# Running edge counts in a graph kernel: opened on PE by an identity product and copied out by ACT, with the ranking's totals added on DVE and wider slabs

## The chip, the cores and the metric

One core of a Trainium2 chip runs the whole program. The metric is the device time of one launch in microseconds (us), taken as the median of several runs. PE is TensorE, DVE VectorE, ACT ScalarE, POOL GpSimd and SP SyncE.

## What is computed

A graph of 3125 nodes with 64 features and 100,000 edges (source, destination, 32 edge features) goes through four blocks, each followed by a residual and a layer norm. The edges come sorted by destination.

```python
# block 1: three of these (2, 2 and 1 heads)
alpha = sum(q[dst] * (k[src] + e), -1) / sqrt(C);  a = exp(alpha - segment_max(alpha, dst)[dst])
out = segment_sum(a / (segment_sum(a, dst)[dst] + 1e-16) * (v[src] + e), dst) + x @ Ws + bs
# blocks 2 and 3: five graph attention layers with self loops, and one without
logit = leaky_relu(al[src] + ar[dst]);  alpha = segment_softmax(logit, dst)
out = segment_sum(alpha[:, None] * h[src], dst) + b
# block 4: attention with 8 heads, grouped by source
```

Blocks 2 and 3 depend on an edge only through its two nodes, so the kernel works them as dense layers over a matrix that says how many edges go from each source to each destination. That matrix of counts is made along the way in block 1.

## The kernel before, in words

The program is a row of phases with a barrier between them; within a phase each engine runs its own list in order and waits on semaphores.

**Ranking** (`sort_edges`). The 782 columns of 128 edges are given a place in a table of edge records. For each column `c`, PE spreads the node numbers (`ps_row`, L361), turns a one-hot of them (`ps_lo`, L365), looks up the first free slots (`ps_look`, L372) in `taken`, and then adds the column to the totals: an identity product of `taken` opens `ps_taken` (L374) and a one-hot product closes it (L375). ACT copies `ps_taken` back to `taken` (L386). DVE compares (`same`, L495) and picks (`found`, L502), and between columns it runs two longer blocks for each batch of 23 columns: the next batch's one-hots (`hots`, L429 and L431), and after the last column of a batch a part of the ranking by source. POOL scatters 23 columns of records per batch (L333), once DVE has staged them.

**Three convolutions** (`attend_rows`). Each takes 240 groups of 512 edge places (4 for each of 128 partitions). The code is a software pipeline: `body(i)` does step 0 of group `i`, step 1 of `i-1`, step 2 of `i-2` and step 3 of `i-3`, on each engine in its own order. The names that matter here:

- `ps_cand`/`ps_max` (in the bank `ps_top`), `ps_q` and `ps_turn`: small float32 products and transposes of steps 2, 1 and 0 on PE.
- `count` (L1100): products of the destination one-hot (`hot16`) with four source one-hots (`hot_src`) into `ps_count`, as wide as the third of the sources that this convolution counts: 1000, 1000 and 1200 columns in pieces of 500 or 400.
- `snap` (L1226): DVE adds `ps_count` to the running total of the group before, kept in a ring of four, and SP writes each to the table `totals` in DRAM.
- `ps_sum` (L1134) gets the weighted values; `wval` (L1220) is what DVE makes for it out of ACT's exponent (L1195); `sums` (L1290) is the running sum, `diff` (L1296) the logits less the maximum.
- ACT makes the last source one-hots itself: `distance` is a square (L1181, L1183), then a Relu (L1188).

The end of a body on DVE is `sums` and `diff`; PE's next body begins with a transpose that waits for `diff` of the group before:

```python
                    if on(2):
                        g = i - 2
                        pe.wait_ge(s["top_ready"], g + 1)
                        if past(g, 1):
                            pe.wait_ge(s["diff_ready"], g)
```

**Slabs** (`turn_counts`). For each of 25 blocks of 128 sources, SP loads a slab of `totals` (1.6 MB in pieces of 512 bytes), DVE turns running totals into counts by a subtraction, PE transposes, ACT copies, DVE marks the absent edges, and SP writes 1.6 MB of counts and 0.8 MB of marks. The dense layers and block 4 follow; the change does not touch their instructions.

## Time and profile before

| | us |
|---|---|
| median of 3 runs | 10781.56 (10781.29 to 10831.29) |
| profiled execution, its own time | 10786.22 |
| its span in the trace | 10784.4 |
| PE busy | 7439.2 (69%) |
| DVE busy | 7596.1 (70%) |
| ACT busy | 4922.1 (46%) |
| POOL busy | 6404.2 (59%) |

The profiled execution's time is 1.8 us above its span. The ranking loop runs from about 215 to 1414 us of the span, the three convolutions from 1486 to 6801, the slabs from 6864 to 7352. Shares of busy time are averages over phases that are limited by different things, so the table says which engine is much used, not which one sets the time of a phase.

### The profile page before, as it was taken

The page shows a single profiled execution, that of the slowest core. Times are in us where ns is not written, and L with a number is a line of the kernel's source. Part 1 is how long each engine was busy: PE and PEld are TensorE (multiplying, and loading weights), DVE is VectorE, ACT ScalarE, POOL GpSimd, SP SyncE. Part 2 cuts the span into 40 slices and gives each one's busy share as a digit, 9 for nine tenths or more (in the row PEclk, how much of TensorE's full clock was granted, in tenths as well). Part 3 has the DMA queues.
Part 4 walks back from the last instruction along what each step waited for, and adds up shares of the span by engine and source line. Part 5 has one row for each costly group of instructions (what it writes and reads, how often), then busy time and mean ns, then how long its engine had stood idle before and what let it go on. Part 6 is the DMA issues. An engine that isn't in the chain of part 4 may idle for free. (4 is left out here: it accounts for less than half of the span.)

```text
span 10784.4 us, 171981 instructions
## 1 busy us (share of the span) xinstructions
PE 7439.2 (69%) x36752; PEld 5186.1 (48%) x36752; DVE 7596.1 (70%) x21413; ACT 4922.1 (46%) x10085; POOL 6404.2 (59%) x5433
## 2 busy tenths in 40 slices
PE   2999967777756777775777777223466544699996
PEld 2777744444434444443555554222122122399996
DVE  6555557777747777774777777326888988767775
ACT  0333336666635666663666666212223222344553
POOL 0677745555535555553555554525888987566774
PEclk9999999999968999986888888656788877756665
DMA  2111124555564545574455557565554654322234
GB/s 93 24 25 25 23 78 136 136 136 136 134 82 125 136 136 136 136 122 85 140 142 140 142 140 128 144 209 210 181 199 178 218 179 174 125 60 61 64 64 40
DMA packets 1703323, 1305.91 MB, mean 121 GB/s; under 512 B 1393202, under 2 KB 1501442, under 8 KB 1678530
## 3 DMA queue, kind: packets, MB, share of 16 engines
q1 hardware_dynamic: 1497858, 1025.41, 31.5%
q0 software_dynamic: 173568, 269.81, 14.0%
q10 hardware_dynamic: 31680, 8.12, 0.3%
q8 instruction: 96, 1.57, 0.1%
q14 instruction: 121, 0.99, 0.0%
HBM read 767.45 MB, written 535.24 MB: 121 GB/s over the span
## 5 line engine op out<-in xcount | busy, mean ns | idle before, releaser
L1079 POOL DMA_INDIRECT got<-table_conv,rec x2880 | 2809.7, 976 | 2209.1 <-issue 1780.3
L1399 POOL DMA_INDIRECT edges_by_src<-held_meta,held_place x782 | 1798.8, 2300 | 654.2 <-DMA held_place<-held_slots 418.0
L1100 PE MATMUL ps_count<-hot_src,hot 128*128 128x500 f16 (+1 forms) x6720 | 1856.4, 413 | 161.6 <-DVE snap L1226 134.5
L1134 PE MATMUL ps_sum<-wval,hot 128*128 128x66 f32 (+1 forms) x5760 | 876.7, 300 | 600.9 <-DVE wval L1220 600.7
L1188 ACT ACTIVATE hot_src<-distance,ones 128x1500 f16<-128x1500 f32 (+1 forms) x720 | 1172.9, 1629 | 25.1
L333 POOL DMA_INDIRECT edges_by_dst<-send,slots x782 | 832.2, 1064 | 581.0 <-DVE send L513 353.1
L703 POOL DMA_INDIRECT got<-table_heads,rec x880 | 865.4, 983 | 511.0 <-issue 241.2
L1134 PEld LDWEIGHTS ps_sum<-wval,hot 128*128 128x128 f32 x5760 | 778.4, 210 | 756.0 <-DVE wval L1220 544.1
L1220 DVE TENSOR_TENSOR wval<-wval,pairs 128x256 f32<-128x256 f32 x720 | 311.1, 432 | 1100.7 <-ACT wval L1195 1098.0
L1100 PEld LDWEIGHTS ps_count<-hot_src,hot 128*128 128x128 f16 x6720 | 719.3, 121 | 722.9 <-issue 450.0
L1561 PE MATMUL ps_dense<-pair,table_nodes 128*65 128x512 f32 (+1 forms) x2100 | 850.5, 558 | 251.0 <-DVE pair L1653 251.0
L1226 DVE TENSOR_TENSOR snap<-snap,ps_count 128x1000 f32<-128x1000 f32 (+1 forms) x720 | 904.0, 1255 | 84.7 <-DMA edge_totals<-snap 82.5
L1205 DVE TENSOR_SCALAR hot_src<-column,rec 128x1000 f16<-128x1000 f16 (+3 forms) x2160 | 952.3, 446 | 0.0
L1176 ACT ACTIVATE ex<-ex_in 128x2 f32<-128x2 f32 (+1 forms) x720 | 146.3, 203 | 1668.0 <-DVE ex_in L1265 1663.3
L1181 ACT ACTIVATE distance<-column,rec 128x1000 f32<-128x1000 f16 (+1 forms) x720 | 841.4, 1169 | 0.0
L1587 ACT ACTIVATE pair<-pair,al 128x3200 f32<-128x3200 f32 x150 | 444.3, 2962 | 591.9 <-DVE pair L1640 591.9
L1561 PEld LDWEIGHTS ps_dense<-pair,table_nodes 128*65 128x65 f32 x2100 | 281.1, 139 | 820.4 <-issue 611.5
L1111 PE MATMUL ps_top<-ident,top 128*128 128x128 f32 x1200 | 291.9, 311 | 503.2 <-DVE diff L1296 483.2
L1640 DVE SCALAR_TENSOR_TENSOR pair<-u_row,al,v_row 128x3200 f32<-128x3200 f32 x150 | 531.0, 3543 | 7.4 <-PE ps_dense L1561 7.2
L1111 PEld LDWEIGHTS ps_top<-ident,top 128*128 128x128 f32 x1200 | 144.7, 149 | 795.6 <-DVE top L1281 554.1
L1653 DVE SCALAR_TENSOR_TENSOR pair<-pair,count 128x3200 f32<-128x3200 f32 x150 | 521.9, 3482 | 0.9
L1612 DVE SCALAR_TENSOR_TENSOR v_row<-pair,al,v_row 128x3200 f32<-128x3200 bf16 x144 | 511.4, 3551 | 15.1
(282 smaller groups left out, 17170.8 us busy)
## 6 DMA issues: line engine op xcount, KB each, us to landing
edge_totals<-snap SPq DMA_DIRECT2D x480, 500.0 KB
count<-edge_counts SPq DMA_DIRECT2D x150, 1600.0 KB
edge_totals<-snap SPq DMA_DIRECT2D x240, 600.0 KB
pair<-edges_absent SPq DMA_DIRECT2D x150, 800.0 KB
attr<-edges_by_dst SPq DMA_DIRECT2D x720, 64.0 KB
got<-table_conv,rec POOLq DMA_INDIRECT x2880
pair<-edge_totals SPq DMA_DIRECT2D x25, 1600.0 KB
edge_counts<-count SPq DMA_DIRECT2D x25, 1600.0 KB
```

Source lines behind the costliest of these rows:

```text
L333: pool.indirect_dma_start(records_dst, bass.IndirectOffsetOnAxis(ap=slots[0][0:part, at:at + 1], axis=0), send[0:part, n % 3, c, :], None) ...
L703: pool.indirect_dma_start(got[:, slot, t, :], None, table, bass.IndirectOffsetOnAxis(ap=rec[:, slot, t, 0:1].bitcast(I32), axis=0),).then_ ...
L1079: pool.indirect_dma_start(got[:, slot, t, :], None, table, bass.IndirectOffsetOnAxis(ap=rec[:, slot, t, 0:1].bitcast(I32), axis=0),).then_ ...
L1100: m = pe.matmul(ps_count[:, n, 0:size], hot16[:, sl, :], hot_src[:, sl % 2, t, at:at + size], start=t == 0, stop=t == G - 1)
L1134: m = pe.matmul(ps_sum[:, 0:VW], hot[:, sl, :], wval[:, sl % 2, t, :, :].rearrange("p h c -> p (h c)"), start=t == 0, stop=t == G - 1)
L1181: act.activation(distance[:, half:half + width], column[:, :], ACT.Square, scale=-1.0, bias=rec[:, sl, G - 1, 3:4]).then_inc(s["distance_r ...
L1188: act.activation(hot_src[:, sl % 2, G - 2:G, :].rearrange("p t s -> p (t s)")[:, width - half:2 * width], distance[:, :], ACT.Relu, scale= ...
L1205: return dve.tensor_scalar(hot_src[:, one % 2, t, 0:upto], column[:, 0:upto], rec[:, one, t, 3:4], None, ALU.is_equal)
L1226: dve.tensor_tensor(snap[:, three, :].rearrange("p (n c) -> p n c", n=banks), snap[:, (three - 1) % RING, :].rearrange("p (n c) -> p n c", ...
L1399: pool.indirect_dma_start(self.table, bass.IndirectOffsetOnAxis(ap=self.place[0:part, c:c + 1], axis=0), self.meta[0:part, c, :], None).th ...
L1561: m = pe.matmul(dn.ps[0:D + 1, c, 0:n], st.table[:, b, 0:D + 1], dn.pair[:, b % SLOTS, 512 * c:512 * c + n], start=b == 0, stop=b == NB - 1)
L1640: dve.scalar_tensor_tensor(dn.pair[:, b % SLOTS, :], dn.u[:, :], dn.al8[:, b:b + 1], dn.v[:, :], ALU.add, ALU.max).then_inc(paired, 1)
```

## The change

**Convolutions.** The running total is no longer added by DVE. PE opens each group's `ps_count` with a float32 identity product of the last `snap` (`carry`, L1098), adds the counts on top of it, and ACT copies the whole of `ps_count` to the next `snap` (L1174). In PE's body the counts now stand ahead of `ps_sum`. ACT makes one source one-hot alone (width 1000 or 1200, before one and a half), and its Square and Relu now stand ahead of the exponent of the running maximum. DVE makes three full one-hots (before two and a half), and its `wval` has moved from the front of its body to a place behind `raw`.

**Ranking.** The identity product and ACT's copy are gone; DVE adds `ps_taken` to `taken`.

**Slabs.** Two blocks' slabs come in one load of 3.2 MB, in pieces of 1 KB. The tiles are cut from one larger one for it.

```diff
 # sort_edges, PE and DVE
-                        pe.matmul(ps_taken[:, 0:NB], st.ident[:, :], taken[:, (c - 1) % 2, :], start=True, stop=False)
-                        pe.matmul(ps_taken[:, 0:NB], hot_lo[:, n % 2, j, :], hot_hi[:, n % 2, j, :], start=False,
+                        pe.matmul(ps_taken[:, 0:NB], hot_lo[:, n % 2, j, :], hot_hi[:, n % 2, j, :], start=True,
                                   stop=True).then_inc(updated, 1)
...
-                    act.wait_ge(updated, c + 1)
-                    act.activation(taken[:, c % 2, :], ps_taken[:, 0:NB], ACT.Identity).then_inc(snapped, 1)
...
                     if c >= 1:
                         n, j = divmod(c - 1, SC)
+                        dve.wait_ge(updated, c)
+                        if c >= 2:
+                            dve.wait_ge(looked, c - 1)
+                        dve.wait_ge(snapped, c)
+                        dve.tensor_tensor(taken[:, c % 2, :], taken[:, (c - 1) % 2, :], ps_taken[:, 0:NB],
+                                          ALU.add).then_inc(snapped, 1)
 # attend_rows, PE
+                def carry(i, slot):
+                    for n, (at, size) in enumerate(pieces):
+                        pe.matmul(ps_count[:, n, 0:size], st.ident[:, :], snap[:, (slot - 3) % RING, at:at + size],
+                                  start=True, stop=False)
...
+                    if on(2):
+                        g, sl = i - 2, (slot - 2) % RING
+                        pe.wait_ge(s["hot16_ready"], g + 1)
+                        pe.wait_ge(s["src_ready"], g + 1)
+                        pe.wait_ge(s["snapped"], g + 1)
+                        carry(i, slot)
+                        count(i, slot, range(0, 2))
+                        pe.wait_ge(s["run_max_ready"], g + 1)
+                        pe.matmul(ps_max, turned[:, sl, 0, :], run_max[:, sl % 2, :], start=True, stop=True).then_inc(s["maxed"], 1)
+                        pe.wait_ge(s["last_src_ready"], g + 1)
+                        count(i, slot, range(2, G)).then_inc(s["counted"], 1)
                     if on(3):
                         g, sl = i - 3, (slot - 3) % RING
                         pe.wait_ge(s["weighted"], g + 1)
...
 # attend_rows, ACT
                     if on(3):
                         g, sl = i - 3, (slot - 3) % RING
+                        act.wait_ge(s["counted"], g + 1)
+                        if past(g, RING):
+                            act.wait_ge(s["counts_kept"], 16 * g - 16 * (RING - 1))
+                        act.activation(snap[:, sl, :].rearrange("p (n c) -> p n c", n=banks), ps_count[:, 0:banks, 0:each],
+                                       ACT.Identity).then_inc(s["snapped"], 1)
...
 # attend_rows, DVE
-                        dve.wait_ge(s["counted"], g + 1)
-                        dve.wait_ge(s["snapped"], g + 1)
-                        dve.tensor_tensor(snap[:, three, :].rearrange("p (n c) -> p n c", n=banks),
-                                          snap[:, (three - 1) % RING, :].rearrange("p (n c) -> p n c", n=banks),
-                                          ps_count[:, 0:banks, 0:each], ALU.add).then_inc(s["snapped"], 1)
...
 # turn_counts, SP
-                    if b >= 2:
-                        sp.wait_ge(stepped, 2 * (b - 1))
-                    sp.dma_start(slab[b % 2], by_source[:, :, b * P:(b + 1) * P]).then_inc(slab_in[b % 2], 16)
+                    if b % 2 == 0:
+                        n, wide = b // 2, min(2 * P, NS - b * P)
+                        if n >= 2:
+                            sp.wait_ge(stepped, 2 * (b - 2))
+                        sp.dma_start(slab[n % 2][:, :, 0:wide], by_source[:, :, b * P:b * P + wide]).then_inc(slab_in[n % 2], 16)
```

One body of PE in the first convolution before the change. The names are tiles, output left of the arrow; L1100 are the counts.

```order
L1111 MATMUL ps_top<-ident,top 128x128 x2
L1119 MATMUL ps_q<-node_q,turned 128x64
L1120 MATMUL ps_q<-w_edge,turned 128x256
L1126 MATMUL ps_turn<-ident,hot 128x128
L1127 MATMUL ps_turn<-ident,attr 128x128
L1134 MATMUL ps_sum<-wval,hot 128x66 x4
L1100 MATMUL ps_count<-hot_src,hot_20306 128x500 x4
L1145 MATMUL ps_top<-run_max,turned 128x2
L1100 MATMUL ps_count<-hot_src,hot_20306 128x500 x4
```

The same body after the change, with the identity product L1098 in it (L1105 are the counts, L1150 is `ps_sum`).

```order
L1116 MATMUL ps_top<-ident,top 128x128 x2
L1123 ISA
L1124 MATMUL ps_q<-node_q,turned 128x64
L1125 MATMUL ps_q<-w_edge,turned 128x256
L1128 REGISTER_ALU
L1131 MATMUL ps_turn<-ident,hot 128x128
L1132 MATMUL ps_turn<-ident,attr 128x128
L1098 MATMUL ps_count<-snap,ident 128x500 x2
L1105 MATMUL ps_count<-hot_src,hot_21084 128x500 x4
L1141 MATMUL ps_top<-run_max,turned 128x2
L1105 MATMUL ps_count<-hot_src,hot_21084 128x500 x4
L1150 MATMUL ps_sum<-wval,hot 128x66 x4
```

The identity product and the counts stand ahead of `ps_sum`, which is now the last work of PE's body, ahead of the next body's `ps_top`.

One body of ACT in the first convolution before the change.

```order
L1160 ACTIVATE turned<-ps_turn 128x256
L1162 ACTIVATE away<-ps_turn,big 128x128
L1171 ACTIVATE old<-sums,ex 128x33 x2
L1176 ACTIVATE ex<-ex_in 128x2
L1181 ACTIVATE distance<-column,rec 128x1000
L1183 ACTIVATE distance<-column,rec 128x500
L1187 ISA
L1188 ACTIVATE hot_src<-distance,ones 128x1500
L1195 ACTIVATE wval<-diff 128x8
```

The same body of ACT after it, L1174 being the copy of the counts.

```order
L1165 ACTIVATE turned<-ps_turn 128x256
L1167 ACTIVATE away<-ps_turn,big 128x128
L1173 ISA
L1174 ACTIVATE snap<-ps_count 128x1000
L1181 ACTIVATE old<-sums,ex 128x33 x2
L1187 ACTIVATE distance<-column,rec 128x1000
L1192 ACTIVATE hot_src<-distance,ones 128x1000
L1197 ACTIVATE ex<-ex_in 128x2
L1201 ACTIVATE wval<-diff 128x8
```

The copy stands behind `turned` and `away`, which wait for PE's `ps_turn` of the same body; the second Square (L1183) is gone and the exponent of the maximum (L1176 before, L1197 after) follows the Relu.

## Rows read from the trace of the kernel before

**Rows 1.** Windows: us, busy PE, PEld, DVE, ACT, POOL, granted clock, DMA share, GB/s.

```profile
1510.00:3140.00 1630.00, 1218.21 (x6162) 750.02 (x6162) 1252.82 (x4741) 1052.41 (x2133) 917.61 (x944) 0.91 0.56 132
5050.00:6790.00 1740.00, 1312.01 (x6886) 886.17 (x6886) 1282.75 (x4279) 1127.88 (x1898) 925.58 (x946) 0.86 0.55 138
7900.00:7940.00 40.00, 32.31 (x82) 10.67 (x81) 40.00 (x12) 16.98 (x6) 36.34 (x13) 1.00 0.66 234
```

**Rows 2.** Tile snap, convolution one: ns least/median/most, first and last start.

```profile
L1226 DVE TENSOR_TENSOR snap<-snap,ps_count x240: 1180/1182/1197, 1505.6 to 3146.6; 128x1000 f32<-128x1000 f32 x120
```

**Rows 3.** Tile snap in convolution three.

```profile
L1226 DVE TENSOR_TENSOR snap<-snap,ps_count x240: 1395/1397/1405, 5048.7 to 6794.6; 128x1200 f32<-128x1200 f32 x120
```

**Rows 4.** Timeline of one group, convolution one: start, duration, engine, idle before.

```profile
2204.20 0.15 DVE L1296 TENSOR_TENSOR diff<-logit,ps_top 128x8 f32<-128x8 f32 x1
...
2204.50 0.41 PE L1111 MATMUL ps_top<-ident,top 128*128 128x128 f32 x2 [1.02 <-DVE diff L1296]
2204.53 1.54 ACT L1188 ACTIVATE hot_src<-distance,ones 128x1500 f16<-128x1500 f32 x1
...
2205.62 0.27 PE L1127 MATMUL ps_turn<-ident,attr 128*128 128x128 f32 x1
...
2206.08 0.36 ACT L1160 ACTIVATE turned<-ps_turn 128x256 f32<-128x256 f32 x1
...
2206.21 0.43 DVE L1220 TENSOR_TENSOR wval<-wval,pairs 128x256 f32<-128x256 f32 x1 [1.49 <-ACT wval L1195]
2206.35 0.36 ACT L1162 ACTIVATE away<-ps_turn,big 128x128 f32<-128x128 f32 x1
...
2206.70 1.11 PE L1134 MATMUL ps_sum<-wval,hot 128*128 128x66 f32 x8 [0.81 <-DVE wval L1220]
...
2207.90 1.01 PE L1100 MATMUL ps_count<-hot_src,hot 128*128 128x500 f16 x4
...
2208.96 0.38 PE L1145 MATMUL ps_top<-run_max,turned 128*128 128x2 f32 x2
...
2209.21 1.01 PE L1100 MATMUL ps_count<-hot_src,hot 128*128 128x500 f16 x4
...
2210.80 0.21 DVE L1290 TENSOR_TENSOR sums<-ps_sum,old 128x66 f32<-128x66 f32 x1
2210.94 0.15 DVE L1296 TENSOR_TENSOR diff<-logit,ps_top 128x8 f32<-128x8 f32 x1
```

**Rows 5.** Groups by form: busy us, mean ns, idle before and its releasers.

```profile
L333 POOL DMA_INDIRECT edges_by_dst<-send,slots x782 | 832.2, 1064 | 581.0 <-DVE send L513 353.1 <-issue 227.9
...
L1463 ACT ACTIVATE count<-ps_dense 128x512 f32<-128x512 f32 x150 | 87.1, 598 | 403.7 <-PE ps_dense L1453 403.0
```

**Rows 6.** Timeline, full clock: one block of the dense layers' float32 products.

```profile
7909.50 5.58 PE L1561 MATMUL ps_dense<-pair,table_nodes 128*65 128x512 f32 x14 [1.28 <-DVE pair L1653]
```

**Rows 7.** Timeline of ranking: first scatter, a DVE block, a column on PE.

```profile
249.41 1.15 POOL L333 DMA_INDIRECT edges_by_dst<-send,slots  x1 [248.16 <-DVE send L513]
...
888.91 3.27 DVE L429 TENSOR_TENSOR hot_lo<-iota,lo 128x2944 f16<-128x2944 f16 x1
...
901.27 0.45 PE L361 MATMUL ps_row<-ident,node 128*128 128x128 f32 x1
...
902.18 0.60 PE L374 MATMUL ps_taken<-taken,ident 128*128 128x25 f32 x2
...
902.65 0.45 PE L361 MATMUL ps_row<-ident,node 128*128 128x128 f32 x1
```

**Rows 8.** Timeline of slabs: DMA issues and DVE's wait.

```profile
7107.58 0.32 SPq L1435 DMA_DIRECT2D edge_counts<-count  x1
...
7122.91 0.23 DVE L1472 COPY v_row<-pair 128x128 f32<-128x128 f32 x1 [15.36 <-DMA pair<-edge_totals]
...
7187.37 0.32 SPq L1435 DMA_DIRECT2D edge_counts<-count  x1
```

**Rows 9.** DMA from the issue of one slab load to its landing.

```profile
DMA packets 3504, 4.10 MB, mean 301 GB/s; under 512 B 48, under 2 KB 3248, under 8 KB 3376
```

More of the change, by code:

```diff
@@ L959, in attend_rows @@
     pieces = [(n * each, each) for n in range(banks)]
-    half = width // 2
     F16 = mybir.dt.float16
@@ L995, in attend_rows @@
         hot_src = sb("hot_src", [P, 2, G, width], F16)
-        distance = sb("distance", [P, half + width])
+        distance = sb("distance", [P, width])
         snap = sb("snap", [P, RING, width])
@@ L1136, in body @@
                         m.then_inc(s["summed"], 1)
-                    if on(2):
-                        g, sl = i - 2, (slot - 2) % RING
-                        pe.wait_ge(s["hot16_ready"], g + 1)
-                        pe.wait_ge(s["src_ready"], g + 1)
-                        if past(g, 1):
-                            pe.wait_ge(s["snapped"], g + 1)
-                        count(i, slot, range(0, 2))
-                        pe.wait_ge(s["run_max_ready"], g + 1)
-                        pe.matmul(ps_max, turned[:, sl, 0, :], run_max[:, sl % 2, :], start=True, stop=True).then_inc(s["maxed"], 1)
-                        pe.wait_ge(s["last_src_ready"], g + 1)
-                        count(i, slot, range(2, G)).then_inc(s["counted"], 1)
                 pipeline(pe, body)
@@ L1172, in body @@
                                            scale=ex[:, sl % 2, h:h + 1]).then_inc(s["scaled"], 1)
+                    if on(1):
+                        g, sl = i - 1, (slot - 1) % RING
+                        if past(g, 1):
+                            act.wait_ge(s["last_src_ready"], g)
+                        act.activation(distance[:, :], column[:, :], ACT.Square, scale=-1.0,
+                                       bias=rec[:, sl, G - 1, 3:4]).then_inc(s["distance_ready"], 1)
+                        if past(g, 2):
+                            act.wait_ge(s["counted"], g - 1)
+                        act.wait_ge(s["distance_ready"], g + 1)
+                        act.activation(hot_src[:, sl % 2, G - 1, :], distance[:, :], ACT.Relu, scale=-1.0,
+                                       bias=st.ones[:, 0:1]).then_inc(s["last_src_ready"], 1)
                     if on(2):
@@ L1202, in body, with source @@
                     three, two, one = (slot - 3) % RING, (slot - 2) % RING, (slot - 1) % RING
-                    def source(t, upto=width):
-                        return dve.tensor_scalar(hot_src[:, one % 2, t, 0:upto], column[:, 0:upto], rec[:, one, t, 3:4], None,
-                                                 ALU.is_equal)
+                    def source(t):
+                        return dve.tensor_scalar(hot_src[:, one % 2, t, :], column[:, :], rec[:, one, t, 3:4], None, ALU.is_equal)
                     if on(0):
@@ L1270, in body @@
                         dve.tensor_reduce(raw[:, par, :, :], by_head(prod[:, :, :]), AX.X, ALU.add).then_inc(s["raw_ready"], 1)
+                    if on(3):
+                        g = i - 3
+                        dve.wait_ge(s["att_ready"], g + 1)
+                        dve.tensor_tensor(wval[:, three % 2, :, :, 0:C], bcast(wval[:, three % 2, :, :, C], 3, C),
+                                          by_head(pairs[:, three, :, 0:D]), ALU.mult).then_inc(s["weighted"], 1)
+                    if on(1):
+                        g, par = i - 1, one % 2
                         if past(g, 2):
@@ L1282, in body @@
                                           ALU.max).then_inc(s["top_ready"], 1)
-                        source(2, width - half).then_inc(s["src_ready"], 1)
+                        source(2).then_inc(s["src_ready"], 1)
                     if on(3):
@@ L1322, in __init__ @@
     def __init__(self, nc, sb, psum):
-        self.xt = sb("x_columns", [P, NS])
-        self.u = sb("u_row", [P, NS])
-        self.v = sb("v_row", [P, NS])
-        self.pair = sb("pair", [P, SLOTS, NS])
-        self.count = sb("count", [P, SLOTS, NS])
+        self.tiles = sb("dense_tiles", [P, 3 + 2 * SLOTS, NS])
+        self.xt, self.u, self.v = (self.tiles[:, k, :] for k in range(3))
+        self.pair = self.tiles[:, 3:3 + SLOTS, :]
+        self.count = self.tiles[:, 3 + SLOTS:3 + 2 * SLOTS, :]
         self.al, self.ar, self.al8, self.al2, self.tmp, self.top, self.ucol, self.vcol = (
@@ L1405, in turn_counts @@
 def turn_counts(nc, st, dn, totals, edge_counts, absent, held, batches):
-    slab = [dn.pair[:, k, :].rearrange("p (b s) -> p b s", s=P) for k in range(2)]
-    step = [dn.pair[:, 2, :].rearrange("p (b s) -> p b s", s=P), dn.v.rearrange("p (b s) -> p b s", s=P)]
-    whole_count = [dn.count[:, k, :] for k in range(2)]
+    slab = [dn.tiles[:, 3 + 2 * k:5 + 2 * k, :].rearrange("p a c -> p (a c)").rearrange("p (b s) -> p b s", s=2 * P)
+            for k in range(2)]
+    step = [tile.rearrange("p (b s) -> p b s", s=P) for tile in (dn.xt, dn.v)]
+    whole_count = [dn.tiles[:, 7 + k, :] for k in range(2)]
     gone = [dn.u[:, k * (NS // 2):(k + 1) * (NS // 2)].bitcast(mybir.dt.bfloat16) for k in range(2)]
```

39 lines of the change are left out of this document (9 added, 30 removed).

## Prediction

> **What bounds the kernel now.** I read the windows first, to see how busy each engine is inside a stage and what clock PE is granted there. In the first convolution DVE is busy 1252.82 of 1630 us and PE 1218.21, at a granted clock of 0.91; in the third the clock is 0.86 [rows 1]. No engine is full, so a chain of waits sets the pace. The tile `snap`, made once per group, gives the pace: 239 steps from 1505.6 to 3146.6, which is 6.87 us a group [rows 2], and from 5048.7 to 6794.6, 7.31 us, in the third [rows 3]. Then the timeline of one group [rows 4]. PE's `ps_top` waits for DVE's `diff`; DVE's `wval` waits 1.49 us for ACT's exponent, which is queued behind a Relu of 1.54 us; `ps_sum` waits for `wval`. DVE adds the totals between `wval` and its work for the maximum. So the loop goes round DVE and ACT, and PE's counts have room beside it: the clock of 0.91 costs little, since most of PE's lateness is absorbed.
>
> **The convolutions.** What goes: DVE's add of 1.18 us a group [rows 2], half a one-hot on ACT, and the wait of `wval`, which moves behind other work, so that the exponent has long been done. If that were all, the group would get shorter. What comes is a round trip on PE. The carry of a group needs `snap` of the group before; ACT makes that copy in the same body behind `turned` and `away`, and those wait for PE's `ps_turn`. PE, in order, stands at the carry meanwhile. Behind the carry stand the counts, then `ps_sum`, which used to be ahead of them; DVE's `sums` waits for `ps_sum`, `diff` is queued behind `sums`, and PE's next `ps_top` waits for `diff`. So everything in PE's body is now on one loop. At full clock, in us:
>
> - `diff` to `ps_top`: 2204.20 to 2204.50, 0.30. `ps_top` to the end of `ps_turn`: to 2205.62 + 0.27, 1.39 [rows 4].
> - handover to ACT 0.05, `turned` 0.27 from start to start, `away` 0.36 less the same overlap of 0.09: 0.59 [rows 4].
> - the copy: no row has 1000 columns out of PSUM on ACT. 512 take 598 ns [rows 5] and `turned`'s 256 take 0.36 [rows 4], 0.93 ns a column, so about 1.04 for 1000 and 1.23 for 1200. Bounds 0.95 and 1.2. Handover 0.06.
> - the carry: float32. A dense block of six products of 512 columns and one of 128 takes 5.58 us for 14 records, two for each product [rows 6] at a clock of 1.00 [rows 1]; less some 0.18 of tail that is 1.67 ns a column. So 2 x 500 columns are 1.67, and 3 x 400 are 2.00. At half clock twice that.
> - the counts and the maximum: four of eight 500-column products in 1.01 with the tail, 0.83 without; the maximum 0.25 (2208.96 to 2209.21); the other half 0.83 [rows 4].
> - `ps_sum` 1.11, handover 0.07, `sums` 0.14 to `diff` [rows 4].
>
> The sum is 0.30 + 1.39 + 0.59 + 1.04 + 0.06 + 1.67 + 0.83 + 0.25 + 0.83 + 1.11 + 0.07 + 0.14 = 8.28 us. In the third convolution the carry adds 0.33, the counts 0.34, the copy 0.19, and one transpose less takes 0.1: 9.04. DVE's own work, 1252.82/1630 x 6.87 = 5.3 less 1.18 and plus half a one-hot [rows 1], and ACT's, 1052.41/1630 x 6.87 = 4.4 before and about as much after [rows 1], lie beside it.
>
> Now the clock. PE's part of the loop is 6.08 us (6.65 in the third) and nothing absorbs it any more. At the mean clock of before it takes 6.08/0.91 = 6.68, a group 8.9; and 6.65/0.86 = 7.73, a group 10.1. The stretch of small products and waits ahead of the dense one is as long as before (from `ps_sum` through `ps_turn`, now with a wait of about 1.7 us for ACT in one piece), so I expect no better clock; and when the granted clock falls after such a stretch, the carry and counts behind it are what run at 1.2 GHz. I take 9.1 and 10.1. The price is 480 x (9.1 - 6.87) = 1070 and 240 x (10.1 - 7.31) = 670, together +1740. At a full clock all the time it is 480 x 1.41 + 240 x 1.73 = +1090; at a mean of 0.8 the groups are 9.8 and 10.7, +2220. SP's writes of `totals` and POOL's gathers lie beside the loop: they had 6.87 us a group and now have more.
>
> **The ranking.** A column takes 902.65 - 901.27 = 1.38 us on PE; from the identity product to the next column are 0.47 [rows 7], of which the one-hot product stays, so some 0.95 to 1.0 remain. The totals now go PE, DVE, PE, a loop of about 0.5 that fits beside the next column's two transposes. But each DVE block between columns (3.27 for one half of the one-hots alone [rows 7], two blocks of about 3.9 a batch) now stops PE nearly in full, because the look-up needs DVE's add; before, PE ran two columns ahead. A batch would be 23 x 0.97 + 7.4 = about 30 us. POOL needs 1064 ns and some 0.29 of issue a scatter (227.9/782) [rows 5], 23 x 1.355 = 31.2 us a batch. So POOL becomes the bound there: what it can gain is its wait for DVE, 353.1 [rows 5] less the 248.16 ahead of the first scatter [rows 7] = 105 us, and about 9 of an earlier start. I take -100; bounds 0 (blocks cost as much as the product saves) and -115.
>
> **The slabs.** Four blocks take 7187.37 - 7107.58 = 79.8 us, 20.0 each; DVE waits 15.36 for a slab [rows 8]. A load is issued behind the marks of the block before, so only one is on its way, behind 2.4 MB of writes: 4.10 MB at a mean of 301 GB/s [rows 9]. Now two blocks share a load: 5.6 MB at 301 GB/s are 18.6, and DVE, PE and ACT of two blocks about 13.8 (two subtractions, the first block's marks, ACT's copies of the second, marks and issue): 32.4 against 40.0. Twelve pairs give -90; bounds -40 and -160, the latter if 1 KB pieces run as fast as the large writes. A rule that speaks against more: the Trainium skill, DMA: Bandwidth & Descriptors, in its opening table, gives 512 bytes as the least size for line rate, so that by it doubling 512-byte pieces brings nothing per byte and only the fewer round trips count. The mean of 301 GB/s behind such pieces [rows 9] neither proves nor refutes it. By it the term stays at -90; without it, it could reach -160.
>
> **Sum.** 1740 - 100 - 90 = +1550 on the profiled execution's 10786.2, so 12336; the median of the runs lies 4.7 lower, so 12330 us.
>
> **Rivals.** (1) The same loop at full clock: the carry makes PE's work denser (1.67 + 1.66 us of wide products in one stretch instead of 1.66), so the clock may stay at 2.4 GHz. For it: 4 us of dense work; against it: the wait of 1.7 us stays. 10782 + 1090 - 190 = 11680. (2) The clock falls further, to a mean of 0.8 in the convolutions, since each fall lengthens the loop and the waits in it: 10782 + 2220 - 190 = 12810. (3) Faster than before: ACT's copy is hidden, because it can start as soon as the counts end, and PE's loop does not close through `sums` and `diff`; the group is then PE's own 6.1 us at full clock, and 720 x 0.8 + 190 come off: 10010. For it: DVE and ACT each have under 5 us. Against it: the copy stands behind `turned` in ACT's list and `ps_sum` is last in PE's, as the order of the changed body shows. It decides only if 1.4 us of the 8.28 disappear, that is, more than the whole copy. (4) The convolutions as forecast, but ranking and slabs bring nothing: 12520; inside the range.
>
> **How the numbers follow.** Forecast with its own range of 12100 to 12600: 0.50, rival 4 in it. Rival 1: 0.25 (11550 to 11900). Rival 2: 0.18. Rival 3: 0.03. A price of the loop between (1) and none, with a time under 11550: 0.04. The range goes from 11650 to 12800 and leaves out less than 2 in 10. A measurement of this kernel can tell a change of about 0.5%, 54 us. Slower by more than that: 0.96; within it 0.01; faster 0.03.
>
> **What would show it.** In the profile after: `snap` on ACT at about 1.0 us; PE idle some 1.7 us ahead of the identity product, released by ACT; DVE idle ahead of `sums`, released by PE's `ps_sum`, for 3 us or more; no wait of `wval`; steps of 8.9 to 9.4 and 10.1 us between copies; POOL's scatters with almost no wait for DVE; two blocks of slabs in some 32 us. The forecast is wrong if the step stays near 7, which would mean that PE does not stand at the carry, or if the granted clock differs much from 0.91 and 0.86.

## The result, and the profile after

The changed kernel takes 12747.17 us (12740.52 to 12750.57, 4 runs), the kernel before 10799.62 on the same chip (10781.29 to 10831.29, 4 runs): 1.180 times as long (95% interval 1.177 to 1.183). The forecast was 12330 with a range of 11650 to 12800. The direction, the loop and its waits came as described; the convolutions cost 346 us more than forecast, and that is the clock. The profiled execution takes 12750.57, its span is 12748.8.

Windows of the first and the third convolution after, with the columns of [rows 1]:

```profile
1440.00:3680.00 2240.00, 1703.18 (x7102) 972.18 (x7102) 1089.62 (x4494) 1043.56 (x2131) 911.16 (x940) 0.86 0.40 96
6210.00:8800.00 2590.00, 2018.94 (x8318) 1233.72 (x8316) 1087.95 (x4034) 1119.07 (x1898) 904.50 (x941) 0.81 0.38 93
```

The granted clock has fallen from 0.91 to 0.86 and from 0.86 to 0.81. The tile `snap`, now written by ACT, in convolutions one and three:

```profile
L1174 ACT ACTIVATE snap<-ps_count x240: 985/1005/1006, 1431.9 to 3686.0; 128x1000 f32<-128x1000 f32 x120
L1174 ACT ACTIVATE snap<-ps_count x240: 1152/1172/1172, 6204.1 to 8804.1; 128x1200 f32<-128x1200 f32 x120
```

From the first to the last copy that is 2254.1/239 = 9.43 us a group against 6.87 [rows 2], and 2600.0/239 = 10.88 against 7.31 [rows 3]; the second convolution has 9.43 too. The copy takes 1.005 us. The timeline of two groups in a row, with the columns of [rows 4], shows the loop, and something that a mean does not:

```profile
2399.11 1.91 PE L1098 MATMUL ps_count<-snap,ident 128*128 128x500 f32 x4 [1.72 <-ACT snap L1174]
...
2400.86 1.01 PE L1105 MATMUL ps_count<-hot_src,hot 128*128 128x500 f16 x4
...
2402.69 1.00 PE L1150 MATMUL ps_sum<-wval,hot 128*128 128x66 f32 x8
2403.79 0.23 DVE L1292 TENSOR_TENSOR sums<-ps_sum,old 128x66 f32<-128x66 f32 x1 [3.15 <-issue]
2403.93 0.15 DVE L1298 TENSOR_TENSOR diff<-logit,ps_top 128x8 f32<-128x8 f32 x1
...
2404.23 0.41 PE L1116 MATMUL ps_top<-ident,top 128*128 128x128 f32 x2 [0.54 <-DVE diff L1298]
...
2405.62 0.38 ACT L1165 ACTIVATE turned<-ps_turn 128x256 f32<-128x256 f32 x1 [1.29 <-PE ps_turn L1132]
2405.90 0.36 ACT L1167 ACTIVATE away<-ps_turn,big 128x128 f32<-128x128 f32 x1
2406.15 1.01 ACT L1174 ACTIVATE snap<-ps_count 128x1000 f32<-128x1000 f32 x1
...
2407.30 3.50 PE L1098 MATMUL ps_count<-snap,ident 128*128 128x500 f32 x4 [1.72 <-ACT snap L1174]
...
2413.57 0.23 DVE L1292 TENSOR_TENSOR sums<-ps_sum,old 128x66 f32<-128x66 f32 x1 [4.59 <-issue]
```

PE stands 1.72 us for the copy, the copy stands behind `turned` and `away`, `sums` idles for 3.15 or 4.59 us, and nobody waits for `wval`. ("issue" ahead of `sums` names no releaser; by the order of the rows it is `ps_sum`.) The identity product takes 1.91 us once and 3.50 the next time. From one to the next is 2407.30 - 2399.11 = 8.19 us, and the group with the slow product lasts 2413.57 - 2403.79 = 9.78. All of PE's work and waits are in these 8.19 us: 1.72 for the copy, 0.54 for `diff`, and 5.93 of its own. Windows of 1 us around the second one:

```profile
2406.00:2407.00 1.00, 0.00 (x0) 0.00 (x0) 1.00 (x6) 1.00 (x3) 0.82 (x1) 1.00 0.41 168
2407.00:2408.00 1.00, 0.70 (x1) 0.50 (x2) 1.00 (x5) 1.00 (x4) 0.87 (x1) 0.54 0.89 344
2408.00:2409.00 1.00, 1.00 (x2) 0.34 (x1) 0.98 (x3) 0.91 (x2) 0.69 (x2) 0.50 0.36 98
2409.00:2410.00 1.00, 1.00 (x3) 0.40 (x2) 0.00 (x0) 0.91 (x2) 0.70 (x2) 0.50 0.14 33
2410.00:2411.00 1.00, 1.00 (x4) 0.28 (x3) 0.00 (x0) 0.00 (x0) 0.71 (x1) 0.75 0.23 66
2411.00:2412.00 1.00, 1.00 (x8) 0.62 (x6) 0.00 (x0) 0.00 (x0) 0.00 (x0) 1.00 0.48 72
```

The granted clock, the third number from the end, is 1.00 for most of the time that PE stands idle, 0.50 (1.2 GHz) for about 3 us from just ahead of the identity product nearly to its end, and 1.00 again for the counts. In this group that costs 3.50 - 1.91 = 1.59 us. Of the 240 identity products of the first convolution 80 take 1.9 us, as the first one above, and the other 160 (67%) are slowed in part or in whole. Four records make one group's product; their least, median and largest ns are:

```profile
L1098 PE MATMUL ps_count<-snap,ident x960: 582/1037/1175, 1425.6 to 3682.2; 128*128 128x500 f32 x192
```

The steps from one product to the next fall mainly into three kinds: 77 of 8.2 us, some 130 of 9.9, and 24 of about 11.2 in which the low stretch reaches into the counts too. Laid over PE's rows, the 625 us of low clock between the first and the last copy are 487 on the identity product, 102 on the counts, 5 on the small product between them and 30 in the wait ahead of the identity product. Work of 594 us at half speed is a loss of 297, or 1.24 us a group: 9.43 - 8.19. In the third convolution 238 of 240 identity products are slowed; of 969 us of low clock 787 lie on them, 123 on the counts and 60 in the wait, a loss of 1.90 us a group. Over all three convolutions, in the page's list of groups:

```profile
L1098 PE MATMUL ps_count<-snap,ident 128*128 128x500 f32 (+1 forms) x3360 | 2317.8, 843 | 1276.2 <-ACT snap L1174 1274.3
```

The ranking, with the columns of [rows 5] for the group and those of [rows 7] for the first scatter and one column on PE:

```profile
L333 POOL DMA_INDIRECT edges_by_dst<-send,slots x782 | 857.5, 1097 | 481.0 <-DVE send L514 243.2 <-issue 237.8
```

```profile
241.58 1.15 POOL L333 DMA_INDIRECT edges_by_dst<-send,slots  x1 [240.34 <-DVE send L514]
...
900.38 0.45 PE L359 MATMUL ps_row<-ident,node 128*128 128x128 f32 x1
...
900.59 0.18 DVE L498 TENSOR_TENSOR taken<-taken,ps_taken 128x25 f32<-128x25 f32 x1 [0.40 <-PE ps_taken L372]
...
901.33 0.45 PE L359 MATMUL ps_row<-ident,node 128*128 128x128 f32 x1
```

POOL waits 240.34 us ahead of the first scatter and about 3 in all the others (243.2 - 240.3): it is the bound, as forecast. A column is down from 1.38 us to 0.95. The stage ends 74.7 us earlier (the first memset of `snap` starts at 1411.7, before at 1486.4). The stage of the slabs begins with a load of `held_meta`, and the stage behind it with the next one: at 8871.6 and 9269.0, 397.4 us apart, before at 6864.0 and 7367.3, 503.4 apart. The timeline of one pair, and the DMA traffic from its load's issue to its landing:

```profile
8927.25 0.95 SPq L1435 DMA_DIRECT2D dense_tiles<-edge_totals  x1
8945.18 0.23 DVE L1477 COPY dense_tiles<-dense_tiles 128x128 f32<-128x128 f32 x1 [18.80 <-DMA dense_tiles<-edge_totals]
...
8957.91 0.93 SPq L1435 DMA_DIRECT2D dense_tiles<-edge_totals  x1
8975.52 0.26 DVE L1477 COPY dense_tiles<-dense_tiles 128x128 f32<-128x128 f32 x1 [18.49 <-DMA dense_tiles<-edge_totals]
```

```profile
DMA packets 3951, 5.68 MB, mean 321 GB/s; under 512 B 499, under 2 KB 3699, under 8 KB 3832
```

A pair takes 8975.52 - 8945.18 = 30.3 us, two blocks took 40.0 before [rows 8].

The account of the spans: convolutions 480 x 2.57 + 240 x 3.57 = +2091, ranking -75, slabs -106. That is +1910, and the spans differ by +1964. The rest, and a little more, lies in block 4, whose code is the same: from its first to its last `group_max` 1328.5 us after and 1268.2 before.

### The profile page after: what moved, and what is told of

It reads as the page before. It is cut to its first block and busy times, and to the rows that moved or that the text cites. A ratio compares the mean times of both kernels' runs of the same rounds, so it can differ in the third digit from the quotient of the medians.

```text
span 12748.8 us, 174911 instructions
## 1 busy us (share of the span) xinstructions
PE 8847.9 (69%) x38546; PEld 5697.0 (45%) x38546; DVE 7153.7 (56%) x21475; ACT 4740.3 (37%) x9303; POOL 6426.4 (50%) x5433
## 3 DMA queue, kind: packets, MB, share of 16 engines
q14 instruction: 127, 1.04, 0.0%
## 5 line engine op out<-in xcount | busy, mean ns | idle before, releaser
L1098 PE MATMUL ps_count<-snap,ident 128*128 128x500 f32 (+1 forms) x3360 | 2317.8, 843 | 1276.2 <-ACT snap L1174 1274.3
L1098 PEld LDWEIGHTS ps_count<-snap,ident 128*128 128x128 f32 x3360 | 848.1, 273 | 2076.5 <-issue 2054.8
L1105 PE MATMUL ps_count<-hot_src,hot 128*128 128x500 f16 (+1 forms) x6720 | 1713.8, 390 | 0.0
L1105 PEld LDWEIGHTS ps_count<-hot_src,hot 128*128 128x128 f16 x6720 | 748.0, 119 | 1074.4 <-issue 785.7
L1211 DVE TENSOR_SCALAR hot_src<-column,rec 128x1000 f16<-128x1000 f16 (+1 forms) x2160 | 1119.0, 525 | 0.0
L333 POOL DMA_INDIRECT edges_by_dst<-send,slots x782 | 857.5, 1097 | 481.0 <-DVE send L514 243.2
L1566 PE MATMUL ps_dense<-dense_tiles,table_nodes 128*65 128x512 f32 (+1 forms) x2100 | 848.7, 557 | 252.2 <-DVE dense_tiles L1658 252.2
L1192 ACT ACTIVATE hot_src<-distance,ones 128x1000 f16<-128x1000 f32 (+1 forms) x720 | 852.2, 1184 | 66.2
L1150 PEld LDWEIGHTS ps_sum<-wval,hot 128*128 128x128 f32 x5760 | 750.7, 192 | 86.4 <-DVE wval L1269 3.9
L1174 ACT ACTIVATE snap<-ps_count 128x1000 f32<-128x1000 f32 (+1 forms) x720 | 763.6, 1061 | 0.0
L1150 PE MATMUL ps_sum<-wval,hot 128*128 128x66 f32 (+1 forms) x5760 | 721.2, 268 | 3.4 <-DVE wval L1269 3.4
L1592 ACT ACTIVATE dense_tiles<-dense_tiles,al 128x3200 f32<-128x3200 f32 x150 | 444.3, 2962 | 591.9 <-DVE dense_tiles L1645 591.9
L370 PE MATMUL ps_look<-taken,lo_t 128*128 128x25 f32 x1564 | 463.6, 384 | 283.1 <-issue 283.0
L1566 PEld LDWEIGHTS ps_dense<-dense_tiles,table_nodes 128*65 128x65 f32 x2100 | 280.7, 139 | 820.2 <-issue 609.9
L370 PEld LDWEIGHTS ps_look<-taken,lo_t 128*128 128x128 f32 x1564 | 391.3, 311 | 501.6 <-issue 501.1
```

The costliest lines, as they stand in the source:

```text
L333: pool.indirect_dma_start(records_dst, bass.IndirectOffsetOnAxis(ap=slots[0][0:part, at:at + 1], axis=0), send[0:part, n % 3, c, :], None) ...
L370: pe.matmul(ps_look[:, (c - 1) % 2, 0:NB], lo_t[:, (c - 1) % 2, :], taken[:, (c - 1) % 2, :], start=True, stop=True).then_inc(looked, 1)
L1098: pe.matmul(ps_count[:, n, 0:size], st.ident[:, :], snap[:, (slot - 3) % RING, at:at + size], start=True, stop=False)
L1105: m = pe.matmul(ps_count[:, n, 0:size], hot16[:, sl, :], hot_src[:, sl % 2, t, at:at + size], start=False, stop=t == G - 1)
L1150: m = pe.matmul(ps_sum[:, 0:VW], hot[:, sl, :], wval[:, sl % 2, t, :, :].rearrange("p h c -> p (h c)"), start=t == 0, stop=t == G - 1)
L1192: act.activation(hot_src[:, sl % 2, G - 1, :], distance[:, :], ACT.Relu, scale=-1.0, bias=st.ones[:, 0:1]).then_inc(s["last_src_ready"], 1)
```

## The experiments

Line numbers in the rows are each kernel's own.

**1. The rest of the change without the product: DVE adds the totals.** The identity product and ACT's copy go; DVE's add stands in front of its body; the reordering, the one-hots' split, ranking and slabs stay.

```diff
-                        carry(i, slot)
-                        act.activation(snap[:, sl, :]..., ps_count[:, 0:banks, 0:each], ACT.Identity)...
+                        dve.tensor_tensor(snap[:, three, :]..., snap[:, (three - 1) % RING, :]...,
+                                          ps_count[:, 0:banks, 0:each], ALU.add).then_inc(s["snapped"], 1)
```

> The changed kernel, but with DVE's add of the totals back (behind the one-hots at the front of its body) in place of the identity product and ACT's copy; the reordered body, the ranking and the slabs stay. Theory (the carry and the wait for ACT's copy make the loss): the loop loses 1.67 us of carry, the copy and the wait, so PE's body closes in 5.6 to 6.0 us a group in convolutions one and two and 5.9 to 6.4 in three, against 9.43 and 10.88 in the changed kernel; the whole near 9.9 to 10.1 ms, faster than the kernel before. Rival (the reordering alone, with ps_sum last in PE's body, makes the loss): the step stays above the 6.87 and 7.31 of before, and the whole above 10.8 ms.

Measured: 9869.44 us (9866.17 to 9879.55), 0.916 of the kernel before (0.912 to 0.919); groups of 5.85, 5.83 and 6.03 us at a clock of 0.97, 0.97 and 0.96.

```profile
L1217 DVE TENSOR_TENSOR snap<-snap,ps_count x240: 1175/1189/1198, 1429.2 to 2826.5; 128x1000 f32<-128x1000 f32 x120
```

The groups are where the theory had them and the time lies just under its 9.9 to 10.1 ms. So everything else in the change is worth 911 us (against the 10780.83 of the kernel before, measured beside it), and the product with its copy, in place of DVE's add, costs 2878. The rival, that the reordering alone makes the loss, is refuted; run 9 asks what the product does without the reordering.

**2. ACT's copy ahead of `turned` and `away`.**

```diff
 # attend_rows, ACT, body
+                    if on(3):   # counted, counts_kept, then the copy
+                        act.activation(snap[:, sl, :]..., ps_count[...], ACT.Identity).then_inc(s["snapped"], 1)
                     if on(0):
                         act.wait_ge(s["turns_ready"], i + 1)
```

> The changed kernel with one thing moved: ACT's copy of the counts stands at the front of ACT's body, ahead of turned and away, so it runs beside ps_sum and the small products. Theory: PE's wait of 1.72 us ahead of the identity product goes; the step is 6.5 to 7.2 us in convolutions one and two and 7.0 to 7.9 in three, and the granted clock rises from 0.86 to 0.95 or more, since the wait in one piece is what precedes its fall; the whole 10.7 to 11.2 ms. Rival (the float32 carry is slow by itself): the wait goes, but the carry stays at 3.4 us, so the step is 8.0 or more and the whole above 11.6 ms.

Measured: 10504.36 us (10500.33 to 10506.98), 0.974 of before (0.971 to 0.977); groups of 6.54, 6.54 and 7.27 us at a clock of 0.99.

```profile
L1098 PE MATMUL ps_count<-snap,ident 128*128 128x500 f32 (+1 forms) x3360 | 1470.3, 567 | 118.9 <-ACT snap L1166 118.3
```

One statement moved up in ACT's list takes 2243 us off. PE's wait for the copy falls from 1274 us over all groups to 118, and with it nearly all of the low clock is gone: the product's record has a mean of 567 ns, in the kernel after 843. The groups and the clock are as the theory had them; the time lies under its 10.7 to 11.2 ms.

**3. PE kept busy while it waits.** Eight extra products of 500 columns a group, whose result is never read, ahead of the wait for the copy, in the first two convolutions alone.

```diff
+                        if banks < 3:
+                            for _ in range(FILL):   # FILL = 8
+                                pe.matmul(ps_count[:, 2, 0:each], hot16[:, sl, :], hot_src[:, sl % 2, 0, 0:each], start=True, stop=True)
                         pe.wait_ge(s["snapped"], g + 1)
                         carry(i, slot)
```

> The changed kernel with eight more half-width count products a group in convolutions one and two only, into a PSUM bank nobody reads, in the place where PE waits for ACT's copy; the wait itself stays. They are extra work, 1.67 us at full clock. Theory (the clock falls because of the wait, and the carry pays for it): the granted clock in convolutions one and two is 0.98 or more, the carry takes 1.8 us instead of 3.4, and the step falls from 9.43 to 8.2 to 8.5 us although PE does more; convolution three, without the filling, stays at 10.88. Rival (carry slow by itself, or simply more work on PE): the carry stays at 3.4 and the step is 9.4 or more.

Measured: 12131.77 us (12114.36 to 12142.85), 1.125 of before (1.121 to 1.129), 615 us under the kernel after with more work on PE. Groups of 8.13 us in the first two convolutions at a clock of 1.00, and 10.88 at 0.81 in the third, which was left as it was.

```profile
1440.00:3370.00 1930.00, 1801.43 (x9003) 1060.29 (x9001) 1107.11 (x4498) 1043.73 (x2130) 912.36 (x940) 1.00 0.48 112
```

All as the theory had it, with a step just under its 8.2 to 8.5. Of the 9.43 us, 1.30 are the clock, and the loop at full clock is 8.13.

**4. The changed convolutions alone** in the kernel before, one run.

> The kernel before with the changed convolutions alone; ranking and slabs as before. Theory: steps of 9.43 and 10.88 us as in the changed kernel, so the whole is that of the changed kernel plus 75 (ranking) and 106 (slabs), about 12.93 ms. Rival (a part of the 1.95 ms comes from the other two edits through what follows them): the whole lies 60 us or more away from that.

Measured: 12938.03 us; groups of 9.43, 9.43 and 10.88 us, clocks as in the kernel after. The time is the one expected, and the convolutions don't depend on the other two edits.

**5. The kernel before once more,** one run, for block 4.

> The kernel before, unchanged, for one more profile. The profiled execution of before spent 1268 us in block 4 (from the first to the last group_max of its heads), while the profiles of the kernel after and of four other versions, whose block 4 is the same code, spent 1322 to 1338 us there. Theory: block 4 varies from execution to execution with the granted clock, and the execution of before that was profiled first was a short one; then this one shows 1320 to 1335 us there, with the total near 10800 to 10840. Rival: something that the change leaves behind (memory layout, a transfer) makes block 4 longer; then this one shows 1265 to 1275 again, with a total near 10750 to 10790. The convolutions should repeat at 6.87, 6.86 and 7.31 us a group either way.

Measured: 10787.74 us; block 4 takes 1271.0 us (9411.6 to 10682.6); groups of 6.86, 6.87 and 7.31. The theory missed and the rival's number came; runs 9 and 10 leave open what it rests on.

**6. The kernel before with PE kept busy:** three extra products of constants, ahead of the wait for `wval`, in the first two convolutions.

```diff
+                        if banks < 3:
+                            for _ in range(3):
+                                pe.matmul(ps_count[:, 2, 0:each], column[:, 0:P], column[:, 0:each], start=True, stop=True)
                         pe.wait_ge(s["weighted"], g + 1)
```

> The kernel before, with three extra 500-column f16 products of constants on PE (0.62 us at full clock) ahead of its wait for the weighted values, in the first two convolutions alone; their results are overwritten by the next counts' start or never read. Theory (PE's work lies beside the loop over DVE and ACT before the change, so that the clock costs nothing there): the step stays within 6.80 to 6.95 us, although the mean clock rises from 0.91 toward 1.00, and the time stays within 0.7% of before. Rival (the clock costs as it does in the changed kernel, where filling took 1.30 us off a group): the step falls below 6.6 us and the time by more than 100 us.

Measured: 10778.94 us (10742.55 to 10813.16, 10 runs), 0.999 of before (0.997 to 1.000).

```profile
L1229 DVE TENSOR_TENSOR snap<-snap,ps_count x240: 1180/1183/1197, 1505.0 to 3148.1; 128x1000 f32<-128x1000 f32 x120
1510.00:3140.00 1630.00, 1285.49 (x6871) 743.53 (x6869) 1251.73 (x4737) 1047.07 (x2131) 915.48 (x943) 0.99 0.56 132
```

The clock rises from 0.91 to 0.99 and the group stays at 1643.1/239 = 6.87 us: in the first two convolutions before the change the clock cost nothing, since PE's counts lay beside the loop; the third was not filled. The same cure is worth 1.30 us a group in the kernel after, where they lie on it. Block 4 takes only 1225.8 us in this profile (9411.6 to 10637.4).

**7. `ps_sum` back ahead of the identity product and the counts.**

```diff
 # attend_rows, PE, body
+                    if on(3):
+                        g, sl = i - 3, (slot - 3) % RING
+                        pe.wait_ge(s["weighted"], g + 1)
+                        ...
+                        for t in range(G):
+                            m = pe.matmul(ps_sum[:, 0:VW], hot[:, sl, :], wval[:, sl % 2, t, :, :]..., start=t == 0, stop=t == G - 1)
+                        m.then_inc(s["summed"], 1)
                     if on(2):
                         ...
                         carry(i, slot)
                         ...
-                    if on(3):   # the same lines
```

> The kernel after, with ps_sum moved back ahead of the identity product and the counts in PE's body, as it stood before the change. Theory (everything in PE's body is on one loop because the copy is waited for with nothing to do, and ps_sum stands behind the counts): ps_sum's 1.1 us now lies inside the wait of 1.72 for ACT's copy, which shrinks to some 0.6, and sums and diff are made beside the counts; with a shorter wait the clock falls less. Step 6.9 to 7.9 us in the first two convolutions, 7.7 to 9.0 in the third, total 11.4 to 11.9 ms or less. Rival (the product's own time and not the place of things makes the loss; the order of PE's work is irrelevant): the step stays at 9.0 to 9.5.

Measured: 11999.82 us (11998.33 to 12021.32), 1.113 of before (1.111 to 1.115); groups of 8.51, 8.51 and 9.62 us at clocks of 0.90, 0.90 and 0.85. Better by 0.92 us a group, but missed: I had 6.9 to 7.9. The timeline says why:

```profile
2406.15 1.11 PE L1139 MATMUL ps_sum<-wval,hot 128*128 128x66 f32 x8 [1.87 <-DVE wval L1269]
...
2407.09 1.89 PE L1098 MATMUL ps_count<-snap,ident 128*128 128x500 f32 x4
```

A wait for `wval`, which the change had put late in DVE's body, takes the place of the wait for the copy. While `ps_sum` was the last work of PE's body, `wval` came early enough, late as it stands on DVE.

**8. Moves 2 and 7 together.**

> The kernel after, with both moves: ps_sum ahead of the identity product on PE, and ACT's copy of the counts ahead of turned and away. Theory: the copy (1.06 us with its handovers) then lies wholly beside ps_top, ps_q and ps_turn (1.4) and ps_sum (1.1), PE waits for nothing at the identity product, and the group is PE's own work: 6.1 to 6.6 us in the first two convolutions and 6.7 to 7.3 in the third, with a clock near 1.00; the total is 10.1 to 10.5 ms, faster than before. Against the version without the identity product (5.85, 5.83, 6.03) it should stay slower by the 1.67 us or so of PE time less what that version loses to DVE. Rival (some other wait, for instance of wval, which now stands late on DVE, takes the place of the copy): the step stays at 6.9 or above with PE idle ahead of ps_sum.

Measured: 12002.34 us (11999.22 to 12004.66), 1.112 of before (1.110 to 1.114); groups of 8.52, 8.52 and 9.62 us. The theory, 6.1 to 6.6 us a group, missed, and the rival that I had named holds: nothing is gained over run 7, since the copy was no longer waited for. Against run 2, from which it differs by the place of `ps_sum` alone, the time is 1498 us longer: a move that is right with an early `wval` is wrong with a late one.

```profile
2406.26 1.11 PE L1139 MATMUL ps_sum<-wval,hot 128*128 128x66 f32 x8 [1.87 <-DVE wval L1271]
```

**9. These two moves and `wval` back at the front of DVE's body.**

```diff
 # attend_rows, DVE, body, on top of run 8
                         dve.tensor_scalar(hot16[:, slot, :], iota16[:, :], rec[:, slot, 0, 1:2], None, ...
+                    if on(3):
+                        dve.wait_ge(s["att_ready"], g + 1)
+                        dve.tensor_tensor(wval[...], ...).then_inc(s["weighted"], 1)
```

> The kernel after with three moves: ps_sum ahead of the identity product on PE, ACT's copy ahead of turned and away, and wval back at the front of DVE's body. The version with the first two moves alone had PE wait 1.87 us for wval ahead of ps_sum. Theory: the wval wait was all that was left; without it PE waits for nothing of size, and the group is PE's own 6.1 us: 6.1 to 6.6 us a group in the first two convolutions and 6.6 to 7.2 in the third, clock near 1.00, total 10.1 to 10.4 ms, faster than before in spite of the float32 identity product. Rival (ACT's exponent for wval comes late, as it did in the kernel before, where DVE waited 1.49 us for it, or the clock falls for another reason): a step of 6.9 or more, total 10.7 ms or more, with a DVE wait ahead of wval or a clock of 0.9.

Measured: 9859.61 us (9846.47 to 9905.87), 0.916 of before (0.912 to 0.919); groups of 5.77, 5.77 and 6.28 us at clocks of 0.98, 0.99 and 0.99.

```profile
L1166 ACT ACTIVATE snap<-ps_count x240: 1003/1004/1007, 1430.2 to 2808.4; 128x1000 f32<-128x1000 f32 x120
1440.00:2800.00 1360.00, 1320.69 (x7073) 858.12 (x7072) 1069.92 (x4476) 1061.83 (x2122) 921.44 (x940) 0.98 0.69 158
L1098 PE MATMUL ps_count<-snap,ident 128*128 128x500 f32 (+1 forms) x3360 | 1485.8, 571 | 108.6 <-ACT snap L1166 91.8
```

The same products and copies as in the kernel after, in another order, run in 9860 instead of 12747 us, and PE is busy 97% of the first convolution. It beats the kernel before, and stands level with run 1, which has no product at all. My floor for a group, 6.1, was too high. With run 1 it says where the loss comes from: the reordering without the product takes 9869 us, the product with `ps_sum` and `wval` at their old places and the copy in front 9860, and the two together, as the change has them, 12747.

**10 and 11. The changed ranking alone, and the changed slabs alone,** in the kernel before, one run each.

> The kernel before with the changed ranking alone. The profile of the kernel after has the stage end 75 us earlier. Theory (the stages are apart): the first memset of snap stands at 1410 to 1413 us instead of 1486, and the POOL wait for DVE's send is under 250 us. Block 4 (1268 and 1271 us in two profiles of before, 1322 to 1338 us in those of the kernel after and of versions with its convolutions) shows, if the convolutions are what lengthens it, 1225 to 1290 us here; rival: any change of the program shifts it, so 1320 to 1340.

Measured: 10769.88 us. The first memset of `snap` starts at 1413.5, 73 us earlier; POOL's wait for `send` is 243.3 us. The groups are those of before (6.87, 6.87, 7.32). Block 4 takes 1315.6 us (9349.2 to 10664.8), outside of the 1225 to 1290 that I expected if the convolutions lengthened it, and just under the rival's 1320. It takes most of the 73 us back: the whole is only 4 us under the 10773.73 of the kernel before beside it.

> The kernel before with the changed slabs alone. Theory (the stages are apart): from the first to the last load of the marks some 397 us as in the kernel after, against 503 in the kernel before; convolutions at 6.87, 6.86 and 7.31. Block 4 shows 1225 to 1290 us if the convolutions are what lengthens it; rival: 1320 to 1340.

Measured: 10691.93 us; 397.2 us between the two loads of `held_meta` (6865.3 and 7262.5); groups of 6.86, 6.86 and 7.32; block 4 1276.4 us, inside the 1225 to 1290.

## Why the prediction was right, and where it was wrong

**What bounded the kernel before.** A loop over DVE and ACT with PE beside it. Run 6 shows the part on PE: it gets more work and a better clock, and the group stays at 6.87. That a chain of waits and not DVE's own work sets the pace fits run 1, in which DVE has the same add and half a one-hot more and the group is 5.85. Which waits close the chain is a reading of the rows; no run changes DVE's or ACT's part of the kernel before alone.

**The loop after.** Right, with its waits: 1.72 us ahead of the identity product (forecast 1.7), 1.005 for the copy (1.04), `sums` late by 3.15 or more (3). At full clock the loop is 8.13 in run 3, forecast 8.28. PE's own part is 5.93 in the timeline above, not 6.08, since `ps_sum` (1.00) and the small product between the counts (0.14) are shorter than the rows of before that I took (1.11 and 0.25). In run 9, where PE is busy 97% of the time, it is 5.77; the 8.19 are then 5.77, the wait of 1.72 and 0.70 for the wait for `diff` and handovers. A slip in the other direction is small: (5.58 - 0.18)/3200 columns are 1.69 ns, not 1.67, which is 0.02 us a group.

**The clock: the step that failed.** The step read "At the mean clock of before it takes 6.08/0.91 = 6.68, a group 8.9", with "so I expect no better clock" behind it, and I took 9.1 and 10.1. Measured are 9.43 and 10.88. That is 480 x 0.33 + 240 x 0.78 = 346 us, of the 417 by which the time lies above 12330; the rest is block 4 (+60) and ranking (+25), less slabs (-16).

Two things were wrong in the step. First, the clock did not stay at 0.91 and 0.86, it fell to 0.86 and 0.81, a sign that the prediction had named: by the step's own rule that gives 6.08/0.86 + 2.20 = 9.27 and 6.65/0.81 + 2.39 = 10.60, 202 of the 346 us. Second, a mean clock spread over PE's work supposes that the low stretches fall by chance on work and waits alike. They don't: of 625 us of low clock 487 lie on the identity product and only 30 in PE's waits, so nearly all of it is paid for. That is the other 144 us, and more, as the loop was set 0.15 us too long, which hides 108. I had written that "the carry and counts behind it are what run at 1.2 GHz", and did not size it: the carry at half clock is 1.67 more, and in 67% of the groups that gives 8.28 + 1.12 = 9.4.

Run 3 shows the cause: work in the wait, and the clock is 1.00 and the group 1.30 us shorter. The Trainium skill, TensorE: Matmul & The Clock Gate, "A second HAM failure mode: psum-queue depth-cycling", tells of a kernel in which short idles between groups of products make the clock go up and down, with the loss paid between bursts. The windows above agree that it goes up and down, with 0.50 and 1.00 inside one group; here the loss is paid in the product itself, 1.91 us against 3.50. In the third convolution PE's own part is 6.28 (run 9); with the wait for the copy, 450.2/238 = 1.89, and the same 0.70 for the rest a full clock would give about 8.9, an estimate, so about 2.0 us of 10.88 are the clock, and 1.90 by the low clock on PE's rows.

**Ranking.** The mechanism was right, POOL is the bound, and the size was off, 75 for 100. POOL's idle time fell by 581.0 - 481.0 = 100 us, 8 of them ahead of the first scatter, but its scatters became longer, 1097 ns against 1064 [rows 5], which is 782 x 0.033 = 26 us. Run 10 has it alone: 73, for the stage.

**Slabs.** 106 for 90. A pair takes 30.3 us, forecast 32.4: its load is waited for 18.5 to 18.8 as forecast (18.6), and the rest is shorter than my 13.8. The traffic ran at 321 GB/s against 301 [rows 9]; the mean rate is 7% higher. That fits the rule that I quoted (the Trainium skill, DMA: Bandwidth & Descriptors, opening table) better than the 160 us that could have come without it, though writes are mixed in, and no run has the pairing with small pieces, so how much of the 7% the larger pieces bring is not shown. Run 11 has the edit alone: 106.

**Block 4.** Not in the forecast, which took it as untouched: +60 us in the profiled executions. It is PE's stage (busy 1301.92 of 1329) and goes with the granted clock there, 0.65 in its shortest profile (run 6), 0.62 in the kernel before, 0.58 in the kernel after and in run 4, its longest: 1225.8 us in run 6, 1268 and 1271 in two profiles of the kernel before, 1276 in run 11, 1292 in run 9, 1316 in run 10, and 1322 to 1338 in the kernel after and in runs 1 to 4, 7 and 8. So its length does not follow from the convolutions alone: run 10 is long with the old ones, run 9 short with changed ones. Why it settles here or there stays open.

**Rivals.** The time lies outside the forecast's own 12100 to 12600, to which I gave 0.50, and inside the wide range only because that took in the rival of a lower clock. The clock at 1.00 (11680) did not come by itself; run 3 shows that it was there to be had, in two convolutions. The clock near 0.8 (12810) is nearer to what happened than the forecast. It had the right direction, that the change lowers the clock; that its figure fits to 63 us is in part luck, for in the first two convolutions the mean was 0.86 and not 0.8, and the low stretches cost more than a mean says. The faster one (10010) asked for the copy to be hidden and the loop opened; the change did neither, but run 2 does the first and run 9 both, and they are faster than before, 10504 and 9860.

## What to carry to other kernels

When a change puts a round trip into an in-order engine's list, ask first where in both lists the two ends stand: here the same instructions took 12747, 10504 or 9860 us according to where one or three statements stood, and removing one wait at a time showed another behind it (runs 7 and 8). Price the clock by what runs behind the wait, not by the old mean: here a sparse stretch with a wait, followed by the longest product of the period, paid half speed on that product in 67% of the groups of the first convolution and nearly all of the third. Extra products in the wait are a cheap test for it: if the time falls, the clock was on the path; if it stays (run 6), it was not.

## What the runs showed of the hardware that was not expected

- More PE work made the kernel faster: eight useless products a group, 615 us less.
- Hardly any of the low clock lay in the waits that came ahead of it. In the windows shown it is 1.00 in the idle us, and the fall comes at 2407.1, some 1.5 us into the idle and 0.2 us ahead of the product; over the first convolution 30 of 625 us of low clock lie in that wait.
- The same stage of the same code (block 4) differed by 9% between profiles, 1226 to 1338 us, with a granted clock of 0.65 to 0.58; why is open.
- The scatters took 33 ns longer each (3%) in the changed ranking, where POOL issued them almost without waiting for DVE (1097 ns in the kernel after and in run 10, 1064 before).
